# A gated 3x3 convolution on 8 images: loops written out, a reordered weight prologue, and a halved last store

## The edit

The loops over images become Python loops, so that each engine's program holds all eight images one after another. In the prologue the maxima cross partitions by one product of a matrix of ones with diagonals (an identity, a new input, times the maxima of each partition), and VectorE reduces the product; the combined taps are formed on GpSimd; only the borders of `xn` are zeroed. W is laid out tap by tap in the order of use, its load goes ahead of the small constants, and its cast and split are made tap by tap, two taps of the low part ahead of the first step, the others among the first steps. The last 16 rows are stored in two halves.

```diff
-            with pe.Fori(0, B - 1) as i:
-                image(i, False)
-            image(B - 1, True)
+            for i in range(B):
+                image(i, i == B - 1)
...
-            nc.gpsimd.memset(xn[:], 0.0).then_inc(zeroed, 1)
...
-                nc.gpsimd.partition_all_reduce(wmaxall[:, n:n + 1], wmax[:, n:n + 1], P,
-                                               bass.bass_isa.ReduceOp.max).then_inc(wred_done, 1)
+            nc.gpsimd.memset(ones, 1.0)
+            nc.gpsimd.memset(xn[:, 0, 0, :, 1:1 + COLS], 0.0)
+            nc.gpsimd.memset(xn[:, 1, HR - 1, :, 1:1 + COLS], 0.0)
+            for col in (0, SC - 1):
+                ins = nc.gpsimd.memset(xn[:, :, :, :, col:col + 1], 0.0)
+            ins.then_inc(zeroed, 1)
+            pool.wait_ge(w_loaded[0], 16)
+            nc.gpsimd.tensor_tensor(g02, g[:, 0], g[:, 2], ALU.add).then_inc(combined, 1)
+            pool.wait_ge(combined, 1)
+            nc.gpsimd.tensor_tensor(wcomb[1], g02, g[:, 1], ALU.add)
+            nc.gpsimd.tensor_tensor(wcomb[2], g02, g[:, 1], ALU.subtract).then_inc(combined, 1)
...
-            tensor_max(0)
-            tensor_max(1)
             root(0)
-            tensor_max(2)
             split_rows(1, 1, None)
...
@@ ScalarE
-            weights_high(0)
-            weights_high(1)
+            act.wait_ge(norm_loaded, 3 * 16)
+            nc.scalar.activation(warm[:], vec[:, 0:1], ACT.Tanh)
...
-            weights_high(2)
-            act.wait_ge(norm_loaded, 2 * 16)
             keep_m12(0)
-            rows_high(1, 1, 0)
-            rows_high(1, 1, 1)
             hidden_d(0)
             tap_bias(0)
             hidden_c(0)
-            rows_high(1, 1, 2)
+            rows_high(1, 1, 0)
+            act.wait_ge(wscale_done, 2)
+            act.wait_ge(w_loaded[2], 2 * 16)
+            for k in range(W_TAPS):
+                weights_high(k)
+            rows_high(1, 1, 1)
...
@@ VectorE
+                return nc.vector.tensor_scalar(out, eye, wmax[:, n:n + 1], None, ALU.mult)
...
+                link(nc.vector.tensor_reduce(wmaxall[:, c],
+                                             sc[:, 0, 0:count * P].rearrange("p (n k) -> p n k", k=P), AX.X, ALU.max))
...
+            x_low(0, 0, 0)
+            x_low(0, 0, 1)
+            normalise(0, 1, 1)
+            weight_max(2)
+            weight_diagonal(diag_w, 2).then_inc(wmax_done, 1)
+            split_taps(0, 0, 0)
+            split_taps(0, 0, 1)
+            dve.wait_ge(wred_done, 2)
+            weight_scale(2, 1)
+            split_taps(0, 0, 2)
+            split_taps(0, 0, 3)
+            dve.wait_ge(wscale_done, 2)
+            weights_low(0)
+            weights_low(1)
...
+                if p == 0 and e + 2 < TAPS:
+                    weights_low(e + 2)
...
@@ TensorE
+            pe.wait_ge(zeroed, 1)
+            pe.wait_ge(wmax_done, 1)
+            nc.tensor.matmul(sc[:, 0, 0:2 * P], ones, diag, start=True, stop=True).then_inc(wred_done, 1)
...
+            pe.wait_ge(wd_low, 1)
+            conv_slots(0, 0, 0, len(slots) // 2)
+            pe.wait_ge(wd_low, 2)
+            conv_slots(0, 0, len(slots) // 2, len(slots) // 2)
...
-            pe.wait_ge(wlo_done, 3)
+                    if n == 0:
+                        pe.wait_ge(w_low, k + 1)
...
@@ SyncE
+                    if last and q == PAIRS - 1:
+                        for h in range(H):
+                            sp.wait_ge(drained, 4 * (PAIRS * i + q) + 3 + h + DR0)
+                            sp.dma_start(out_v[i, q][:, h], osb[:, h]).then_inc(stored, 16)
+                        continue
```

More of the change, by code:

```diff
@@ L49 @@
 LEAD = 4
-ROLL = 5
 DRAIN_AT = 2
@@ L66, with build @@
 XT_SLOTS = 3
-def build(nc, x, w_d1, w_c1, w_out, w_c2, w_d2, vecs, delta, group_avg, row_mix, out):
+def build(nc, x, w_d1, w_c1, w_out, w_c2, w_d2, vecs, delta, group_avg, eye_in, row_mix, out):
     B, C, R, COLS = x.shape
@@ L109, in build @@
         wstage = sb("wstage", [P, H * TAPS * C - 2 * H * N])
-        wh = sb("wh", [P, H, TAPS, C], F16)
-        wl = sb("wl", [P, H, TAPS, C], F16)
+        wh = sb("wh", [P, TAPS, H, C], F16)
+        wl = sb("wl", [P, TAPS, H, C], F16)
         wdh = sb("wdh", [P, WIN, H, 3, M], F16)
@@ L131, in build @@
         wtmp = sb("wtmp", [P, 3])
-        wscale = sb("wscale", [P, 3])
+        warm = sb("warm", [P, 1])
+        wscale = sb("wscale", [P, 4])
         wdescale = sb("wdescale", [P, 3])
@@ L171, in build, with tap_rows, w_stage, w_tap @@
         wf_c1 = spare[:, nD:nD + nC]
[L172 to L176, removed]
-        osb_flat = osb[:].rearrange("p h n -> p (h n)")
[L178 to L183, removed]
+        eye = spare[:, nD + nC:nD + nC + P]
+        ones = spare[:, nD + nC + P:nD + nC + 2 * P]
+        diag = m12[:, 0:2 * P]
+        diag_w = spare2[:, 3 * nR:3 * nR + P]
+        def tap_rows(a):
+            return a.rearrange("p (h k) -> p h k", h=H)
+        g = wraw.rearrange("p (h y k) -> p y h k", h=H, y=3)
+        g02 = tap_rows(spare2[:, 0:nR])
+        wcomb = [g[:, 0], tap_rows(spare2[:, nR:2 * nR]), tap_rows(spare2[:, 2 * nR:3 * nR]), g[:, 2]]
+        W_TAPS = 5
+        osb_flat = osb[:].rearrange("p h n -> p (h n)")
+        w_pieces = [(slice(0, W_TAPS * H * C), wstage[:]), (slice(W_TAPS * H * C, nW), osb_flat)]
+        def w_stage(k):
+            piece, c = (wstage[:], k) if k < W_TAPS else (osb_flat, k - W_TAPS)
+            return piece[:, c * H * C:(c + 1) * H * C]
+        def w_tap(w, k):
+            return w[:, k].rearrange("p h m -> p (h m)")
+        def wd_window(w, c):
+            return w[:, c].rearrange("p h k m -> p h (k m)")
         x_loaded = [sem(f"x_loaded{q}") for q in range(PAIRS)]
@@ L193, in build @@
         wscale_done = sem("wscale_done")
-        whi_done = sem("whi_done")
-        wlo_done = sem("wlo_done")
+        combined = sem("combined")
+        wd_high = sem("wd_high")
+        wd_low = sem("wd_low")
+        w_high = sem("w_high")
+        w_low = sem("w_low")
         chain = sem("chain")
@@ L258, in _ @@
             load_image(0)
+            for cols, stage in w_pieces:
+                sp.dma_start(stage, w_out.rearrange("p k h m -> p (k h m)")[:, cols]).then_inc(w_loaded[2], 16)
             sp.dma_start(wc2[:], w_c2).then_inc(c_loaded, 16)
             sp.dma_start(wd2[:], w_d2).then_inc(c_loaded, 16)
-            sp.dma_start(dsel[:].rearrange("p b k c -> p (b k c)").bitcast(U16), delta.rearrange("p b k c -> p (b k c)")).then_inc(c_loaded, 16)
+            sp.dma_start(dsel[:].rearrange("p b k c -> p (b k c)").bitcast(U16),
+                         delta.rearrange("p b k c -> p (b k c)")).then_inc(c_loaded, 16)
             sp.dma_start(rmix[:], row_mix).then_inc(c_loaded, 16)
-            for cols, stage in wf_out:
-                sp.dma_start(stage, w_out.rearrange("p h k m -> p (h k m)")[:, cols]).then_inc(w_loaded[2], 16)
-            sp.wait_ge(wlo_done, 3)
+            sp.wait_ge(w_low, TAPS)
             sp.dma_start(osb[:], x_v[0, 0]).then_inc(res_loaded, 16)
@@ L274, in image @@
                 for q in range(PAIRS):
+                    if last and q == PAIRS - 1:
[3 more added lines that the diff above has]
+                        continue
                     sp.wait_ge(drained, 4 * (PAIRS * i + q) + 4 + DR0)
                     sp.dma_start(out_v[i, q], osb[:]).then_inc(stored, 16)
[L278 to L284, removed]
-                image(i, False)
-            image(B - 1, True)
-            sp.wait_ge(stored, 16 * B * PAIRS + ST0)
+                    sp.wait_ge(stored, 16 * (PAIRS * i + q + 1) + ST0)
+                    sp.dma_start(osb[:], x_v[i, q + 1] if q < PAIRS - 1 else
+                                 x_v[i + 1, 0]).then_inc(res_loaded, 16)
+            for i in range(B):
+                image(i, i == B - 1)
+            sp.wait_ge(stored, 16 * B * PAIRS + 16 + ST0)
         def row_window(eng, q, c, part):
@@ L315, in _ @@
             nc.gpsimd.memset(ghalf[:], -0.5)
-            nc.gpsimd.memset(xn[:], 0.0).then_inc(zeroed, 1)
-            def tensor_max(n):
-                pool.wait_ge(wmax_done, n + 1)
-                nc.gpsimd.partition_all_reduce(wmaxall[:, n:n + 1], wmax[:, n:n + 1], P,
-                                               bass.bass_isa.ReduceOp.max).then_inc(wred_done, 1)
+            nc.gpsimd.memset(ones, 1.0)
[9 more added lines that the diff above has]
+            nc.gpsimd.tensor_tensor(wcomb[2], g02, g[:, 1], ALU.subtract).then_inc(combined, 1)
             def root(image):
@@ L371, in ahead @@
                 split_rows(PAIRS * i + q + 2, (q + 2) % PAIRS, IMG * i + STEPS * q + ROWS_AT)
-            with pool.Fori(0, B - 1) as i:
+            for i in range(B - 1):
                 ahead(i, 0)
@@ L385, in _, with taps_high, weights_high @@
             act.dma_start(vec[:], vecs).then_inc(norm_loaded, 16)
+            act.dma_start(eye, eye_in).then_inc(norm_loaded, 16)
```

(133 more changed lines are left out.)

## What the kernel has to compute

```python
# x (8, 256, 64, 64) f32; group norm over 32 groups; W (256, 256, 9)
x = gn(x)                                                  # the residual keeps the raw x
yc = relu(einsum('bnhw,mn->bmhw', x, w_c1) + b_c1)         # 256 -> 64 channels
c  = einsum('bmhw,nm->bnhw', yc, w_c2) + b_c2              # 64 -> 256
yd = relu(conv3x3(x, w_d1, b_d1))                          # 256 -> 64
d  = einsum('bmhw,km->bkhw', yd, w_d2) + b_d2              # 64 -> 9 taps
patches = extract_patches(x)                               # b n 9 h w, zero padded
attn = 1 + tanh(d[:, None] + c[:, :, None])
out = x_raw + einsum('bnkhw,onk->bohw', patches * attn, W)
```

## The kernel as it stood

| what | value |
|---|---|
| time, median of 3 launches (lowest, highest) | 2195.31 us (2193.13, 2198.4) |
| profiled execution: its own time; its span | 2198.33 us; 2196.2 us |
| TensorE busy | 2084.1 us, 95% |
| VectorE busy; ScalarE busy; GpSimd busy | 1788.1 us; 1594.5 us; 698.6 us |
| first product into `acc`; last one ends | 96.9 us; 2190.99 us |
| store of 16 rows, issue to landing (median of 32) | 4.0 us |

### One profiled run, no edit

The page is one execution under the profiler, slowest core; times in us unless marked ns, Lnnn a source line. Parts: engine busy times, 40 slices in busy tenths (PEclk is TensorE's granted clock), DMA queues, the critical chain, the costliest instruction groups (busy, mean ns, idle before and its releaser), DMA issues.

```text
span 2196.2 us, 48424 instructions
## 1 busy us (share of the span) xinstructions
PE 2084.1 (95%) x18032; PEld 875.6 (40%) x18032; DVE 1788.1 (81%) x1822; ACT 1594.5 (73%) x2117; POOL 698.6 (32%) x513
## 2 busy tenths in 40 slices
PE   1599999999989999999999999999998999999998
PEld 1244443444434444344443444444443444444443
DVE  6689877898878987798886988789887898787776
ACT  1577776777767777677776777777777777777765
POOL 1533333333323333233333333233333333333200
PEclk9799999999999999999999999999999999999999
DMA  3020111300112100311102111121111201111101
GB/s 147 20 102 15 40 39 41 116 22 19 40 70 87 40 20 21 117 40 40 40 21 98 40 40 40 40 78 40 40 40 41 98 20 40 40 40 40 39 11 49
DMA packets 27810, 107.93 MB, mean 49 GB/s; under 512 B 1824, under 2 KB 2464, under 8 KB 27296
## 3 DMA queue, kind: packets, MB, share of 16 engines
q1 hardware_dynamic: 27264, 104.47, 12.8%
q10 hardware_dynamic: 288, 0.07, 0.0%
HBM read 70.98 MB, written 33.55 MB: 48 GB/s over the span
## 4 chain that ended last, share of the span: by engine, by line
PE 92%; issue 4%; DVE 2%; ACT 2%; POOL 1%; ACTq 0%; DVEq 0%; POOLq 0%
PE acc L833 66%; PE yp L852 12%; PE sc L788 6%; PE sc L784 3%; PE yp L871 2%; PE yp L880 2%; PE yp L862 1%; ACT t L400 1%; PE acc L807 0%; DVE bnst L563 0%; ACT uh L407 0%; POOL xt L294 0%; POOL xn L316 0%; DVE u L649 0%; DVE wpart L516 0%
## 5 line engine op out<-in xcount | busy, mean ns | idle before, releaser
L400 ACT ACTIVATE t<-sc,vec 128x512 f32<-128x512 f32 x1152 | 713.2, 658 | 502.0 <-PE sc L788 400.0
L649 DVE SCALAR_TENSOR_TENSOR u<-t,xn 128x1024 f32<-128x1024 f32 x576 | 703.6, 1221 | 322.8 <-ACT t L400 321.3
L833 PE MATMUL acc<-uh,wh 64*128 64x512 f16 x4576 | 872.1, 377 | 2.4 <-DVE osb L669 2.4
L833 PE MATMUL acc<-ul,wh 64*128 64x512 f16 x4576 | 865.1, 374 | 0.0
L833 PE MATMUL acc<-uh,wl 64*128 64x512 f16 x4576 | 864.9, 374 | 0.0
L657 DVE TENSOR_TENSOR ul<-u,uh 128x1024 f16<-128x1024 f32 x576 | 708.5, 1230 | 0.0
L407 ACT ACTIVATE uh<-u 128x1024 f16<-128x1024 f32 x576 | 608.9, 1057 | 0.4 <-DVE u L649 0.4
L294 POOL TENSOR_TENSOR xt<-xn 128x528 f32<-128x528 f32 x248 | 327.4, 1321 | 791.2 <-DVE ul L657 587.5
L299 POOL TENSOR_TENSOR xtl<-xt,xth 128x528 f16<-128x528 f32 x248 | 356.0, 1436 | 501.5 <-DVE ul L657 496.1
L833 PEld LDWEIGHTS acc<-uh,wh 64*128 64x128 f16 x4576 | 222.5, 94 | 425.3 <-PE acc L833 156.9
L833 PEld LDWEIGHTS acc<-uh,wl 64*128 64x128 f16 x4576 | 223.4, 94 | 266.9 <-issue 1.3
(11 more groups left out here) (79 smaller groups left out, 822.7 us busy)
## 6 DMA issues: line engine op xcount, KB each, us to landing
xraw<-in_x_dram SPq DMA_DIRECT2D x32, 1024.0 KB, 9.2
osb<-in_x_dram SPq DMA_DIRECT2D x32, 1024.0 KB, 5.2
out_dram<-osb SPq DMA_DIRECT2D x32, 1024.0 KB, 4.0
wstage<-in_w_out_dram SPq DMA_DIRECT2D x1, 1280.0 KB, 14.6
osb<-in_w_out_dram SPq DMA_DIRECT2D x1, 1024.0 KB, 16.0
uh<-in_w_d_dram SPq DMA_DIRECT2D x1, 576.0 KB, 3.9
dsel<-in_delta_dram SPq DMA_DIRECT2D x1, 576.0 KB, 11.9
gavg<-in_group_avg_dram ACTq DMA_DIRECT2D x1, 64.0 KB, 3.8
```

Of the source, the lines that this page charges most:

```text
L400: nc.scalar.activation(t[:, :, h, :], sc[:, h, :].rearrange("p (r c) -> p r c", c=COLS), ACT.Tanh, bias=vec[:, 2 + h:3 + h]).then_inc(t_do ...
L649: nc.vector.scalar_tensor_tensor(out=u[:, l % 2].rearrange("p (r c) -> p r c", c=COLS), in0=t[:].rearrange("p r h c -> p (r h) c"), scalar ...
L833: ins = nc.tensor.matmul(acc[:, m, :].rearrange("p (r c) -> p r c", c=COLS)[:, rows], w[part, h, ORDER[k], m * P:(m + 1) * P], v[part, l % ...
```

## On the chip

Change in run time: -3.2%.

The kernel after takes 2127.26 us (median of 4 launches, 2126.81 to 2127.4) where the one before takes 2196.86 us beside it (4 launches, 2193.13 to 2201.01). The ratio is 0.9682, with a 95% interval of 0.9664 to 0.9701: 69.6 us less. The forecast was 2137 us with a range of 2118 to 2156.

A forecast was written before the change was run, and what follows sets the result against it. The prediction took TensorE, busy for 95% of the span, to bound the kernel, with losses at the start and loop turns. Loops 38, prologue 19 and end 1 sum to 58 us: 2195 - 58 = 2137 us, range 2118 to 2156.

The forecast's parts named there:

- Loops, forecast at 38 us: Turns of the image loops: written out, nothing turns, so 16 + 8 + 14 = 38 us go.
- TensorE's pauses at image starts: At six loop turns TensorE stands still, waiting for nothing the profile shows: 15.9 us in all, counted as 16.
- slow clock behind them: Convolution behind each TensorE pause takes 5.58 us against 4.13 undisturbed, some 1.4 us more per turn, 8 us in all.
- waits for tanh at the others' turns: Five steps into each image, at turns of ScalarE and VectorE: about 14 of 24.9 us on tanh lie outside the prologue.
- Prologue, forecast at 19 us net: Before the main steps: earlier statistics and earlier rows and hidden layer, less 2 to 3 us back, net 19 us.
- The part of the statistics: Prologue: VectorE's statistics wait behind GpSimd's maximum across partitions; without it they start about 10 us earlier.
- The second part: Prologue: third maximum holds up GpSimd's rows and the hidden layer, W's whole cast stands ahead: another 10 to 12 us.
- The 2 to 3 us given back: First steps: VectorE and ScalarE split seven and four taps of W, VectorE with little slack; 2 to 3 us lost.
- A fetch pause on written-out programs: Each image: about ten fetch pauses of 2.98 us, 80 costing 240 us, time near 2380 us; chance of slower 0.03.
- The last store: End of the kernel: half of the last store overlaps the last drain, 1 us gained.

## Afterwards

### Why the time fell further than forecast

**The main cause.** The change gains 69.6 us, where 58 were forecast. With the loops alone written out the kernel took 2153.07 us, 43.1 us less than before; the whole change takes another 25.8 us off that, which belong to the prologue and, with about 1 us by the traces, to the last store. The cost of a loop turn is that of a taken branch: TensorE's branch took 3453 ns in the median and 83 ns where it fell through, and TensorE stood still for 2.5 to 3.0 us. The Trainium skill says this in "Runtime: NRT & Kernel Launch", section "Instruction fetch mechanics": a taken branch whose target lies outside the present window of instructions must fetch it by DMA before the engine goes on, while sequential code is prefetched. The trace agrees: one packet of 16 KB of instructions runs inside each of TensorE's six taken branches and none inside the one that falls through, the instruction queues moved 3.40 MB with loops and 2.81 MB without, and the written-out kernel has no such pause over eight images.

**Loops, forecast at 38 us.** The prediction added TensorE's pauses at image starts (16 us), slow clock behind them (8 us) and waits for tanh at the others' turns (14 us). The mechanism was right and two sizes were off. The waits for tanh five steps into an image were put at 14 us; they are 18.9 us (24.9 less the 5.9 us of the prologue). The slow clock was put at 8 us, by the first turn alone and only for the pauses at the image starts; idle time of 34.9 us out of 44.1 leaves 9.2 us for it. That the two are close is luck in part: the clock fell behind three of the six pauses at image starts, and behind two of the waits for tanh, which the prediction left out. The sum came to 38 where the trace gives 44.1 and the run 43.1.

**Loops, treated as a sum by engine.** The forecast added TensorE's turns (16 us with 8 us of clock) to the others' (14 us). For the change as a whole this did no harm. As a statement on each engine it is false: with only TensorE's loop written out the kernel took 2195.89 us, no gain at all (ratio 0.9992 to 1.0011), with all others' written out 2176.79 us, 19.4 us less. With TensorE's pauses of 15.9 us gone, its waits for tanh behind ScalarE's turns grew from 18.9 to 29.1 us. The clock fell behind each of them, so that it was low for 34.1 us instead of 17.1 and the products took 4.0 us longer; by the traces that leaves 1.7 us gained, less than the launches of the kernel before differ by. ScalarE's pause grew because of when it comes. Where its branch fell into the load of a residual (DMA engines busy for 0.88 to 0.93 of the next 3 us) its first pause was 4.0 to 4.8 us, and where the load was over (0.03) it was 1.5 to 1.8 us. In the kernel before, ScalarE reached its branch after the load at three of the six turns, those where the clock fell behind TensorE's own pause, and near its end at a fourth; without TensorE's pause all six branches fell into the load. This is read from the traces of two kernels; a run that moves the load would prove it. VectorE turned close to ScalarE in both, and no kernel writes out only one of the two.

**Prologue, forecast at 19 us net.** The first product into `acc` comes 26.0 us earlier. The part of the statistics, put at about 10 us, was right in its cause: they start 10.85 us earlier (10.82 instead of 21.67 us), the first convolution starts 13.7 us earlier (32.3 instead of 46.0 us; two splits of small weights no longer stand among the statistics), and with the first two maxima put back on GpSimd's reduction the kernel took 8.5 us longer. The reduction was held for 9.05 us behind GpSimd's last operation there, for 11.42 us in the kernel before. The second part (GpSimd's rows held up by the third maximum, and the whole cast of W ahead of the hidden layer), put at 10 to 12 us, was too low: the second convolution starts 27.0 us earlier, so 13.3 us are gained between the starts of the two. Two runs bear on it: with W found, cast and split whole ahead of the first step the kernel took 6.9 us longer, with the third maximum on GpSimd's reduction 7.5 us longer, as GpSimd's rows started 6.86 us behind a reduction of 0.38 us. The second of these delays W's cast as well as the rows, so the two overlap and need not add. No run puts back alone the zeroing of all of `xn`, the combined taps on VectorE, the order of the loads or the late first tanh, so what each of these is worth within the prologue stays open.

**The 2 to 3 us given back.** This term was wrong. Taps of W are now split in the first steps, and VectorE was expected to hold TensorE up there. From the first product into `acc` to the end of the first image TensorE needs 254.0 us in both kernels, and from that product to the last one 2050.0 us, against 2049.8 with W split whole ahead of the first step: by these traces 0.2 us was given back. One microsecond is lost elsewhere: the second convolution costs 6.21 us instead of 5.23, at a granted clock of 0.66 instead of 0.79. That isn't the price of the split, as it costs 6.39 us where W is split whole.

**A fetch pause on written-out programs**, ten to an image and the way in which the time was to end near 2380 us, did not come: TensorE is busy in all but 2.7 us between its first and last product into `acc`.

**The last store.** Storing it in halves was put at 1 us; the time behind the last product fell from 5.2 to 4.1 us, 1.1 us.

On GpSimd's pauses the Trainium skill has a figure, in "GPSIMD Engine Reference", section "Instruction dispatch": the first call to freshly loaded code on GpSimd also pays about 6 us to load it, with no instruction in the profile. The runs show such pauses beside the reductions, with nothing recorded in them: 6.86 us behind one, 9.05 and 11.42 us ahead of one. They don't show that it is code that is loaded, and the last two are longer than that figure.

### What to carry to other kernels

A loop on several engines costs at every taken branch, and costs more where the pause lets TensorE's clock fall: look for idle time with no releaser at the loop's start and for products at half the clock behind it. Write the loops out on all engines: TensorE's alone gave nothing here, the others' alone 19.4 us, all of them 43.1. Where a loop must stay, look at which transfer is under way as it turns. A short operation on GpSimd of another kind than its neighbours is priced by the pauses around it, so a maximum over partitions that takes 0.4 us there can be dearer than a product with ones and a reduction on VectorE. In a prologue, order the work of each engine by what the first main step needs, and let the weights follow tap by tap.

### What the runs showed of the hardware that was not expected

- Pauses at loop turns don't add over engines: 23.7 us for TensorE's six turns alone, 42.8 us for the others' six, 43.1 us for all.
- ScalarE's pause behind its branch was 1.5 to 1.8 us with the DMA engines at rest (busy share 0.03) and 4.0 to 4.8 us while they carried a load of 1 MB (0.88 to 0.93); at a share of 0.49 it was 2.78 us.
- The length of a pause alone doesn't tell whether TensorE's clock falls behind it. In the kernel before, the granted clock in the next 3.2 us was 0.55 to 0.61 behind the pauses of 2.67, 2.76 and 2.98 us at an image's start, and 1.00 behind those of 2.48, 2.50 and 2.55 us; with all loops but TensorE's written out it also fell behind one of 2.50 us. At a tanh it was 0.50 and 0.51 behind waits of 4.56 and 4.69 us, and 1.00 behind waits of 1.70 to 3.01 us.
